# The row of softmax maxima by VectorE's block transpose and eight small transfers, in place of a TensorE turn and a copy

### Which function is being tuned?

```python
def _L0_attn_ref(x, wq, wk, wv, wo):        # x: 1 x 2048 x 128; 16 heads of 64
    xq = jnp.einsum('bsh,oh->bso', x, wq).reshape(bsz, N_HEADS, seqlen, HEAD_DIM)
    ...
    scores = jnp.einsum('bhid,bhjd->bhij', xq, xk) * SCALE
    scores = jax.nn.softmax(scores, axis=-1)
    out = jnp.einsum('bhij,bhjd->bhid', scores, xv)
    ...
x = x + ga * _L0_attn_ref(h, L0_attn_wq, L0_attn_wk, L0_attn_wv, L0_attn_wo)
h = _layernorm(x, axis=-1) * (1 + cb) + sb
x = x + gb * _L0_ffn_ref(h, ...)
```

### Which lines change?

`peak` becomes 128 x 32, and VectorE transposes it in its four blocks of 32 x 32 right behind the reduction. A block of 32 queries is then 32 elements long on partitions 32g to 32g + 7. SyncE gathers the row from the four blocks, by four transfers for each half of the partitions, each of four partitions with 32 elements. The TensorE job, its bank and VectorE's copy are gone, and the side jobs are counted without it; the send stays at place 26 in the order of SyncE's work.

```diff
@@ -39,9 +39,10 @@
 
 
 LONG_JOBS = (
-    {2: ("q", 0), 6: ("sum", 0), 14: ("k", 0), 18: ("k", 1), 22: ("out", 0), 26: ("shift", 0)},
-    {2: ("q", 1), 6: ("v", 0), 10: ("sum", 0), 19: ("v", 1), 26: ("shift", 0)},
+    {2: ("q", 0), 6: ("sum", 0), 14: ("k", 0), 18: ("k", 1), 22: ("out", 0)},
+    {2: ("q", 1), 6: ("v", 0), 10: ("sum", 0), 19: ("v", 1)},
 )
+SEND_PLACE = 26
 
 LOW_PLACES = (
     {3: ("low q", 0), 15: ("step k", 0), 16: ("low k", 0), 19: ("step k", 1), 20: ("low k", 1)},
@@ -85,8 +86,10 @@
 
     places = [[] for _ in range(4 * PAIRS)]
     for place, (kind, i) in LONG_JOBS[half].items():
-        if sums if kind in ("sum", "out") else pairs if kind == "shift" else project:
+        if sums if kind in ("sum", "out") else project:
             places[place].append((kind, i))
+    if pairs:
+        places[SEND_PLACE].append(("send", 0))
     if pairs:
         for i in range(EARLY_PAIRS, PEAK_PAIRS):
             places[2 * (i - EARLY_PAIRS) + 1].append(("pair", i))
@@ -177,8 +180,8 @@
         peak_copy = sb("peak_copy", [P, 2, BANK])
         peak_parts = sb("peak_parts", [P, 2, PEAK_PAIRS // STRETCHES, STRETCHES])
 
-        peak = sb("peak", [P, HEAD_DIM])
-        shift_sb = sb("shift_sb", [8, 2, P], F32R)
+        peak = sb("peak", [P, 32], F32R)
+        peakT = sb("peakT", [P, 2, 32], F32R)
         gateT = sb("gateT", [P, EXPERTS])
         gate_nat = sb("gate_nat", [EXPERTS, DIM])
         bias_row = sb("bias_row", [1, EXPERTS])
@@ -220,7 +223,7 @@
         hi_ready = sem("hi_ready")
         raw_ready, step_ready, d_hi_ready = sem("raw_ready"), sem("step_ready"), sem("d_hi_ready")
         swapped_hi, swapped_d = sem("swapped_hi"), sem("swapped_d")
-        peak_ready = sem("peak_ready")
+        peak_ready, peak_turned = sem("peak_ready"), sem("peak_turned")
         shift_ready = sem("shift_ready")
         scored, exped, pv_done, o_copied = sem("scored"), sem("exped"), sem("pv_done"), sem("o_copied")
         added = sem("added")
...
@@ -287,13 +290,12 @@
         PAIR_ORDER = [0, 1, 4, 5, 2, 3] + list(range(6, PEAK_PAIRS + EARLY_PAIRS))
         PROLOGUE = PROJECTIONS[:3] + [("low k", 0), ("low k", 1)] + [("pair", n) for n in range(5)] + PROJECTIONS[3:4] \
             + [("pair", n) for n in range(5, 8)] + PROJECTIONS[4:5] + [("pair", n) for n in range(8, 11)] \
-            + PROJECTIONS[5:] + [("pair", n) for n in range(11, PEAK_PAIRS + 1)] + [("shift", 0)] \
-            + [("pair", n) for n in range(PEAK_PAIRS + 1, PEAK_PAIRS + EARLY_PAIRS)]
-
-
-        PROLOGUE_BANKS = (6, 4, 5, 3, 3, 3, 3)
-
-        CASTS, SWAPS, D_SWAPS = 4, 64, 128
+            + PROJECTIONS[5:] + [("pair", n) for n in range(11, PEAK_PAIRS + EARLY_PAIRS)]
+
+
+        PROLOGUE_BANKS = (6, 4, 5, 3, 3, 3)
+
+        CASTS, SWAPS, D_SWAPS, SENDS = 4, 64, 128, 128
 
         END_T = HEADS // 2 - 1
         LAST_JOBS = jobs_at(END_T) + sum(kind in COUNTED for _, _, _, _, plan in units(END_T)
@@ -711,14 +713,15 @@
             sp.dma_start(bias_row[:, :], expert_bias.rearrange("(a e) -> a e", a=1)).then_inc(w_loaded["small"], 16)
 
 
-            def send_shift(job, target_half):
-
-                sp.wait_ge(job_free, job.full)
+            def send_shift(target_unit, target_half):
+
+                sp.wait_ge(peak_turned, target_unit + 1)
                 for odd in (0, 1):
-                    sp.dma_start(
-                        shifts[odd * HEAD_DIM:odd * HEAD_DIM + 1, target_half, :].bitcast(F32),
-                        shift_sb[4 * odd:4 * odd + 4, target_half, :].bitcast(F32),
-                    ).then_inc(shift_ready, 16)
+                    row = shifts[odd * HEAD_DIM:odd * HEAD_DIM + 1, target_half, :].bitcast(F32).rearrange(
+                        "a (j g i) -> a g j i", j=4, g=4)
+                    for g in range(4):
+                        at = g * 32 + 4 * odd
+                        sp.dma_start(row[:, g], peakT[at:at + 4, target_half, :].bitcast(F32)).then_inc(shift_ready, 16)
 
             def swap(parity, i, src, dst, signal):
                 cols = slice(i * BANK, (i + 1) * BANK)
...
@@ -759,8 +762,8 @@
                                     swap_hi(head * CASTS + (CASTS + 2 + i), i, 1 - p)
                                 if kind == "low k":
                                     swap_d(head * 2 + (3 + i), Job(jobs_at(t) + (local - 1)), i, 1 - p)
-                                if kind == "shift":
-                                    send_shift(Job(jobs_at(t) + local), 1 - half)
+                                if kind == "send":
+                                    send_shift(unit + 1, 1 - half)
                                 local += kind in COUNTED
 
             pairs_of_heads(body)
@@ -928,7 +931,7 @@
 
         @block.gpsimd
         def _(pool):
-            pool.memset(peak[:, :], 0.0)
+            pool.memset(peak[:, :].bitcast(F32), 0.0)
             pool.memset(ident[:, :], 0.0).then_inc(consts, 1)
             pool.memset(ones[:, :], 1.0).then_inc(consts, 1)
             pool.wait_ge(consts, 2)
@@ -1058,19 +1061,16 @@
                     dve.wait_ge(peak_free, pairs_earlier + 1)
                     dve.tensor_reduce(peak[:, 0:8], peak_parts[:, :, :, :].rearrange("p b j m -> p (b j) m"),
                                       AX.X, ALU.max).then_inc(peak_ready, 1)
+                    dve.wait_ge(peak_ready, target_unit + 1)
+                    if not (isinstance(target_unit, int) and target_unit < 2):
+                        dve.wait_ge(shift_ready, (target_unit - 1) * SENDS)
+                    dve.transpose(peakT[:, target_unit % 2, :].bitcast(F32), peak[:, :].bitcast(F32)).then_inc(peak_turned, 1)
 
             def taken(i, pairs_earlier, copies_earlier):
 
                 dve.wait_ge(peak_free, pairs_earlier + 1)
                 dve.tensor_reduce(peak_parts[:, :, i // STRETCHES, i % STRETCHES], peak_copy[:, :, :], AX.X,
                                   ALU.max).then_inc(copy_read, 1)
-
-            def keep_shift(job, target_unit, target_half):
-
-                dve.wait_ge(job_full, job.full)
-                if not (isinstance(target_unit, int) and target_unit < 2):
-                    dve.wait_ge(shift_ready, target_unit * 32 - 32)
-                dve.tensor_copy(shift_sb[:, target_half, :], job.ps[0:8, 0:P]).then_inc(job_free, 1)
 
             def invert(part, job):
 
...
@@ -1266,13 +1262,6 @@
                                    start=True, stop=True, tile_position=(b * HEAD_DIM, 0))
                 mm.then_inc(peak_full, 1)
 
-            def turn_shift(job, target_unit):
-
-                pe.wait_ge(job_free, job.earlier)
-                pe.wait_ge(peak_ready, target_unit + 1)
-                pe.matmul(job.ps[0:HEAD_DIM, 0:P], peak[:, :], ident[:, :], start=True, stop=True,
-                          tile_position=(0, 0)).then_inc(job_full, 1)
-
             def tail_job(kind, i):
 
                 job = tail(kind, i)
@@ -1325,7 +1314,7 @@
                                    start=False, stop=kt >= 2, tile_position=(b * HEAD_DIM, 0), skip_group_check=True)
                 if kt < 2:
                     if kt == 0:
-                        pe.wait_ge(shift_ready, unit * 32 + 32)
+                        pe.wait_ge(shift_ready, (unit + 1) * SENDS)
                     for b in range(2):
                         mm = pe.matmul(ps[:, slot + b, :], minus[at[b], :], shifts[at[b], half, :],
                                        start=False, stop=True, tile_position=(b * HEAD_DIM, 0), skip_group_check=True)
...
```

More of the change, by code:

```diff
@@ L54 @@
 )
-COUNTED = ("q", "k", "v", "sum", "shift")
-JOBS_PER_HEAD = 10
+COUNTED = ("q", "k", "v", "sum")
+JOBS_PER_HEAD = 8
 READY_BLOCKS = 12
@@ L232, in build @@
         block = ctx.enter_context(nc.Block())
-        PROLOGUE_JOBS = len(PROJECTIONS) + 1
+        PROLOGUE_JOBS = len(PROJECTIONS)
         def jobs_at(t):
@@ L749, in _ @@
             sp.wait_ge(shifts_zero, 1)
-            send_shift(Job(PROLOGUE_JOBS - 1), 0)
+            send_shift(0, 0)
             def body(t):
@@ L1114, in _ @@
                     low_k(Job(1 + i, PROLOGUE_BANKS[1 + i]), i, 0, i + 1)
-                if kind == "shift":
-                    keep_shift(Job(jobs, PROLOGUE_BANKS[jobs]), 0, 0)
                 jobs += kind in COUNTED
@@ L1144, in body @@
                                     add_head(head - 1, job)
-                                if kind == "shift":
-                                    keep_shift(job, unit + 1, 1 - half)
                                 if kind == "stats":
@@ L1384, in _ @@
                     side(job, kind, i, 1)
-                if kind == "shift":
-                    turn_shift(job, 0)
                 jobs += kind in COUNTED
@@ L1434, in body @@
                                     heads_out = head
-                                if kind == "shift":
-                                    turn_shift(job, unit + 1)
                                 if kind in ("turn", "logits", "weights"):
```

### Where does the old version spend its time?

One profiled execution on the slowest core, in us unless ns is written; L12 is line 12 of the kernel. 1 busy time (PEld: TensorE's weight loads), 2 busy tenths in 40 slices (PEclk: granted clock), 3 DMA queues, 4 the chain that ended last, 5 costly groups with the idle time before them and its releaser, 6 DMA issues. The chain is left out here.

```text
span 1324.4 us, 22283 instructions
## 1 busy us (share of the span) xinstructions
PE 1298.5 (98%) x8792; PEld 705.9 (53%) x8792; DVE 916.0 (69%) x1035; ACT 888.2 (67%) x1096; POOL 1177.7 (89%) x538
## 2 busy tenths in 40 slices
PE   7999999999999999999999999999999999997998
PEld 5544545454545545554545555454545555453787
DVE  6767677677766676676767676776767676868575
ACT  6666766666767667676767667666667676774464
POOL 2499999999999999999999999999999999997544
PEclk9999999999999999999999999999999999998999
DMA  7010202020100102020201102020202001000324
GB/s 209 15 35 1 49 1 49 1 49 1 41 9 9 41 2 49 1 49 1 49 2 25 25 1 49 2 49 1 49 1 49 1 11 39 1 1 23 106 73 88
DMA packets 31962, 41.55 MB, mean 31 GB/s; under 512 B 4298, under 2 KB 15186, under 8 KB 31858
## 3 DMA queue, kind: packets, MB, share of 16 engines
q1 hardware_dynamic: 31714, 40.13, 12.5%
q10 hardware_dynamic: 144, 0.00, 0.0%
HBM read 13.70 MB, written 1.11 MB: 11 GB/s over the span
## 5 line engine op out<-in xcount | busy, mean ns | idle before, releaser
L894 ACT ACTIVATE probs<-ps 128x1024 f32<-128x1024 f32 x512 | 499.1, 1033 | 77.7 <-PE ps L1324 75.0
L1055 DVE TENSOR_REDUCE peak_parts<-ps 128x2 f32<-128x1024 f32 x297 | 362.1, 1223 | 237.0 <-PE ps L1265 235.3
L1342 PE MATMUL ps<-probs,v_sb 128*64 128x512 f32 x2048 | 523.6, 607 | 0.0
L985 POOL TENSOR_TENSOR acc<-acc,probs 128x1024 f32<-128x1024 f32 x192 | 458.5, 2388 | 38.7 <-ACT probs L894 37.3
L985 POOL TENSOR_TENSOR acc_odd<-acc_odd,probs 128x1024 f32<-128x1024 f32 x192 | 460.1, 2396 | 0.0
L836 ACT COPY peak_copy<-ps 128x1024 f32<-128x1024 f32 x215 | 218.4, 1016 | 242.1 <-PE ps L1265 168.3
L1065 DVE TENSOR_REDUCE peak_parts<-peak_copy 128x2 f32<-128x1024 f32 x215 | 260.6, 1212 | 34.1 <-ACT peak_copy L836 34.1
L1342 PEld LDWEIGHTS ps<-probs,v_sb 128*64 128x64 f32 x2048 | 124.1, 136 | 157.1 <-issue 116.4
L1318 PE MATMUL ps<-q_hi,d_swap_hi 64*128 64x512 f32 x512 | 201.9, 394 | 0.4 <-ACT probs L894 0.4
L1318 PE MATMUL ps<-q_hi,d_hi 64*128 64x512 f32 x512 | 201.8, 394 | 0.1
L1324 PE MATMUL ps<-q_hi,d_lo 64*128 64x512 f32 x512 | 200.4, 392 | 0.0
(11 more groups left out here) (226 smaller groups left out, 1577.7 us busy)
## 6 DMA issues: line engine op xcount, KB each, us to landing
k_swap_hi<-k_hi SPq DMA_DIRECT2D x64, 128.0 KB, 2.3
d_swap_hi<-d_hi SPq DMA_DIRECT2D x64, 128.0 KB, 2.3
d_swap_lo<-d_lo SPq DMA_DIRECT2D x64, 128.0 KB, 2.3
q_hi<-weights_dram SPq DMA_DIRECT2D x8, 256.0 KB, 3.5
q_lo<-weights_dram SPq DMA_DIRECT2D x8, 256.0 KB, 4.9
k_hi<-weights_dram SPq DMA_DIRECT2D x8, 256.0 KB, 6.3
k_swap_hi<-weights_dram SPq DMA_DIRECT2D x8, 256.0 KB, 5.4
probs<-in_L_ffn_w_dram SPq DMA_DIRECT2D x2, 512.0 KB, 5.5
```

The lines of the kernel that those rows point to most:

```text
L894: act.activation(probs[:, kt % PROBS, :], ps[:, 2 * place:2 * place + 2, :].rearrange("p a b -> p (a b)"), ACT.Exp, scale=SCALE).then_inc( ...
L985: pool.tensor_tensor(total, total, probs[:, kt % PROBS, :], ALU.add).then_inc(added, 1)
L1055: dve.tensor_reduce(peak_parts[:, :, i // STRETCHES, i % STRETCHES], ps[:, bank:bank + 2, :], AX.X, ALU.max).then_inc(peak_free, 1)
L1342: mm = pe.matmul(ps[at:at + HEAD_DIM, PV_BANK, :], v_sb[:, p, chunk_of(kt) * HEAD_DIM:(chunk_of(kt) + 1) * HEAD_DIM], probs[:, kt % PROBS, ...
```

### What were the times without the change?

| | |
|---|---|
| time, median of 3 runs | 1329.9 us (1328.65 to 1330.2) |
| span of the profiled execution | 1324.4 us |
| TensorE matmul busy (PE) | 1298.5 us, 98% |
| TensorE weight loads (PEld) | 705.9 us, 53% |
| VectorE (DVE) | 916.0 us, 69% |
| ScalarE (ACT) | 888.2 us, 67% |
| GpSimd (POOL) | 1177.7 us, 89% |

### What happened to the run time?

New time over old: 0.9977, so close to no change.

| | before | after |
|---|---|---|
| median of 16 runs each, us | 1328.3 (1324.7 to 1330.4) | 1325.1 (1319.4 to 1326.5) |
| ratio, with 95% interval | | 0.9977 (0.9967 to 0.9986) |
| span of the profiled execution, us | 1324.4 | 1324.6 |
| TensorE matmul busy, us | 1298.5 | 1295.1 |
| TensorE matmuls | 8792 | 8728 |

What follows compares the result with a forecast made beforehand. The prediction took TensorE to bound the kernel; -6.5 us from the loop's turns and +2.9 us in the prologue gave about -3.5 us, so 1326.4 us, range 1321 to 1339.

Steps and rivals of the forecast that it cites:

- TensorE bounds the loop: Whole kernel: TensorE busy 98% of the span, GpSimd 89%, VectorE 69%, ScalarE 67%; work taken off TensorE shortens the loop.
- The size of the turn: Loop: turning the maxima holds TensorE 0.22 us, 31 times; removing it saves about 6.5 us.
- The row just in time: Loop: eight transfers, about 5.6 us issue and 1.1 to land; row near 594.3 us, first used at 594.5, just fits.
- the danger that the prediction named: Loop: 0.1 us more per transfer makes the row 0.6 us late in 31 units; some 18 us waiting, about 1342 us.
- The prologue: Prologue: the first row lands near 49.2 us instead of 46.28, and TensorE stands about 2.9 us more.

### Why was the prediction right, and where it missed?

**The main cause.** The kernel is 0.23% faster (ratio 0.9977, 0.9967 to 0.9986; 0.9992, 0.9978 to 1.0006, when it was measured again) because the loop no longer spends TensorE's time on turning the maxima: from the second to the last reduction, 30 of the 32 units, it takes 1096.3 us where it took 1101.8, 0.18 us for each unit. With a turn of the same shape put back into each unit, its result read by nobody, the loop took 1101.7 us again. The first row now comes later and takes part of this back: with the new loop and the old way of the first row the kernel took 4.6 us less than the kernel before. The forecast was a gain of 3.5 us; 3.1 us were measured, and 2.0 us the second time.

**TensorE bounds the loop.** The prediction said so from busy shares, 98% against at most 89%. It holds: a TensorE turn that nobody reads takes the whole gain of the loop away again, while VectorE's copy, taken out in that kernel too, is worth nothing.

**The size of the turn.** The prediction read a step of 0.22 us from the turn's start to the next product, and priced the 31 turns of the loop at 6.5 us (31 times 0.22 would be 6.8). The units became 0.18 us shorter, 5.5 us over 30 and some 5.7 us over 31. The term was right in kind and about an eighth too large. One product ran beside the turn's first matmul (588.62 us, where the turn starts at 588.61), so the step isn't all the turn's: the eight products of that place took 2.07 us with the turn among them and 1.87 without.

**The row just in time.** The prediction counted 0.25 us for the transpose, 5.6 us of issue and 1.1 us to land, and saw the row 0.2 us ahead of its use in the loop; its own terms give 0.1. The transpose took 0.21 us and the issue 5.00 us, 0.62 us for each transfer, and no unit waited. With the landing time of the prologue (the last issue ends at 48.26 us and TensorE goes on at 49.30, 1.04 us) the row of the shown unit is there at 596.3 us, an estimate. Its weight load starts at 596.87 and its product at 597.1, so the margin is nearer 0.6 us than 0.2. It is there because the transpose follows the reduction at once. With TensorE's turn and VectorE's copy kept and only the two transfers cut in eight, the issue began 2.1 us behind the reduction, not 0.45, every unit waited, and the kernel took 1354.9 us beside 1326.3 us. So the danger that the prediction named, a row that comes late in every unit, was real. It gave 1342 us for 18 us of waiting; its own terms add up to 1344.

The Trainium skill, "Perfetto Trace Analysis", section "DMA Instruction — HWDGE (DVE, Sync)", says that the profiled span of such an instruction is the sequencer's time with the descriptor generator, and that the movement of the data isn't in it. The traces agree: the issue spans end at 48.26 us and the wait for the data at 49.30. The Trainium skill, "DMA: Bandwidth & Descriptors", section "Issuing engines are not separate DMA queues", calls the sequencer's time to start a DMA "usually small relative to the DMA itself". For transfers of 0.5 KB this case differs: one issue takes 0.62 us and eight take 5.00 us, and the data of the last is there 1.04 us after its issue.

**The prologue.** The prediction took the late first row as one stand of TensorE, 2.9 us. The stand came: the row's first use moved from 4.2 to 6.6 us behind the reduction, 2.4 us. TensorE shows a wait of 1.79 us where its clock was low ahead of the row, and of 2.66 us in the second execution of the changed kernel, where it was not. What the prediction missed, and had no term for, is the clock behind the row. The time from the first to the second reduction grew by 4.6 us in the pair of traces, 2.2 us more than the later use explains. In that pair TensorE was granted 0.57 of full speed from 44 to 56 us, and 1.00 before the change. The time from the row's first use to the second reduction follows the clock: it was 26.9 us with none of it at the lower level (the kernel before), 27.3 us with 1.1 us (the new loop with the old prologue), 28.6 us with 4.5 us and 29.0 us with 5.6 us (the changed kernel twice).

With only the prologue changed and the old loop kept, the first unit was again 35.6 us long, and the kernel 0.18% slower (1.0018, 1.0003 to 1.0033), 2.4 us. With the loop changed and the old prologue kept it was 32.0 us long and the kernel 0.31% faster (0.9969, 0.9952 to 0.9986), 4.1 us.

**How much was luck.** In the two profiled executions the sum does not come out: 5.5 us won in the loop stand against 4.6 us lost in the first unit and 1.1 us in the first and the last stage, which the change hardly touches, and the spans are equal. Over the many runs it does: 5.7 us won by the loop in the traces and 2.4 us lost by the prologue in the times make 3.3 us, beside 3.1 us measured. The turn was taken 0.8 us too large and the prologue 0.5 us too large, and these two offset each other. The prologue's 2.4 us are known to within 2 us only, and the repeated comparison (2.0 us, with no change inside its interval) shows how loosely the times hold the sum. Why the prologue costs less over the runs than in the traces was not shown. A likely reason is that the one trace of the kernel before has no low clock in its prologue, while the mean clock of that kernel's runs went from 0.992 to 0.997 beside 0.996 in the trace, so some of them had more time at the lower clock.

**What stays open.** What sets off the fall of the clock was not isolated. The fall began 2.9 us before TensorE stood for the row in the changed kernel's trace (44.6 us), 0.3 us into the stand in its repeat, and at 45.2 us with the old prologue and the new loop, where TensorE never stood for the row. In the six profiled executions with eight transfers for the first row the mean clock from 40 to 60 us was 0.74 to 0.83, also in the kernel that kept TensorE's turn in the prologue and only cut the transfers in eight (0.74); in the two with two transfers it was 1.00 and 0.91. So the longer low stretch goes with the later row, not with the missing turn. This is a connection over eight profiled executions, two of them on one side, and not a cause shown; three of the eight had a low stretch between 20 and 30 us too, ahead of all rows. The kernel in which eight transfers of the first row are shared by two issuing engines was not tried.

### What carries over to other kernels?

When a small job is taken off the bounding engine, the gain is the time that it adds on that engine, times how often it is done. This can be less than the step in a timeline (0.18 us of 0.22 here). To measure it, put the job back unread and in the same shape. When one transfer is cut in several, count the issues, here 0.62 us each on one engine for 0.5 KB and 0.67 us for 2 KB, against the time from the data's being ready to its first use, and do it for the prologue separately: the loop had 7 us to hide them in, the prologue 4. A late start of TensorE's work may come with more than its own length, here 2.2 us of low clock in one trace, so look at the granted clock stretch by stretch as well. The runs of the kernel before spread over 5.7 us, more than the 3.1 us gained, so a change of 0.2% needs many runs and the traces of the stages.

### What did the runs show of the hardware?

An unused 128 x 128 turn in float32 cost 0.18 us in a unit when it used 64 columns of weights, like its neighbours, and 0.46 us when it used 32: half the columns, more than twice the time. The Trainium skill, "TensorEngine Tiling (Array Packing)", section "Key Properties", says "Changing tiling mode (not just tile) drains the TensorE". The timeline agrees: the pair on 32 columns started 1.01 us behind the first of the products before it, the pair on 64 columns 0.91 us, and the next product came 0.33 us behind the 32-column turn, where one ran beside the 64-column turn. Nothing here measures the drain apart from the rest of the 0.46 us.

A transfer of 2 KB and one of 0.5 KB took SyncE about the same time to issue: 1.33 us for two, in the prologue before, and 5.02 us for eight, in the one after. VectorE's transpose of 128 x 32 float32 took 0.21 us, 0.07 us less than its copy of 8 x 128 out of TensorE's output bank (0.28 us).

With half the clock the same pair of matmuls took 0.80 us instead of 0.50 to 0.53. Where the half clock began ahead of a wait, part of it ran out under the wait: in the trace after, the low clock lasts 10.2 us (44.6 to 54.9 us), and the first unit is 2.2 us longer than the later use of the row explains.
